# A four-layer graph network on one core: decoder weights joined, W1 applied behind the hyperedge sums, expert gates applied inside the expert loop, buffers at multiples of 64 bytes

**Profile.** The page is one execution under the profiler, slowest core; times in us unless marked ns, Lnnn a source line. Parts: engine busy times, 40 slices in busy tenths (PEclk is TensorE's granted clock), DMA queues, the critical chain, the costliest instruction groups (busy, mean ns, idle before and its releaser), DMA issues.

```text
span 2016.0 us, 34272 instructions
## 1 busy us (share of the span) xinstructions
PE 1792.7 (89%) x9562; PEld 1430.6 (71%) x9563; DVE 887.9 (44%) x2701; ACT 498.4 (25%) x1301; POOL 488.4 (24%) x858
## 2 busy tenths in 40 slices
PE   4888885899989999999999999999997899999730
PEld 2455554788778878888878878877775788888620
DVE  7877663444434421123221147766666122222145
ACT  0144444322223321111111111111111223232252
POOL 1121222211111100000000012236666523333244
PEclk7999997899999999999999999999998899999955
DMA  4288999899778868877778888878875799999931
GB/s 131 61 294 296 326 325 357 296 321 322 262 246 268 267 230 290 292 245 241 238 249 289 289 279 290 291 240 258 265 249 188 236 363 375 376 375 374 344 116 63
DMA packets 279218, 545.14 MB, mean 270 GB/s; under 512 B 18215, under 2 KB 201041, under 8 KB 275921
## 3 DMA queue, kind: packets, MB, share of 16 engines
q1 hardware_dynamic: 269280, 525.30, 78.1%
q0 software_dynamic: 8032, 17.60, 2.3%
q10 hardware_dynamic: 1808, 1.08, 0.2%
HBM read 415.19 MB, written 128.72 MB: 270 GB/s over the span
## 4 chain that ended last, share of the span: by engine, by line
PE 79%; DVE 6%; DMA 4%; issue 3%; DVEq 2%; POOL 2%; SPq 2%; ACT 2%; POOLq 0%; ACTq 0%
PE psum L1075 45%; PE psum L1172 8%; PE psum L562 7%; PE psum L572 7%; PE psum L972 3%; PE psum L969 3%; PE psum L991 2%; PE psum L1154 2%; PE psum L554 1%; SPq L798 1%; POOL route L771 1%; DMA route<-expert_rows_in 1%; DMA counts_src_on_rows<-blk 1%; DMA blk<-counts_src_on_rows 1%; DVE digits L1511 1%
## 5 line engine op out<-in xcount | busy, mean ns | idle before, releaser
L1075 PE MATMUL psum<-xsa,blk 128*128 128x512 f32 x2500 | 640.8, 404 | 11.7 <-DVE xsa L1616 10.1
L1075 PEld LDWEIGHTS psum<-xsa,blk 128*128 128x128 f32 x2500 | 457.3, 189 | 99.1 <-issue 12.7
L1075 PE MATMUL psum<-xsb,blk 128*128 128x512 f32 (+1 forms) x1875 | 415.9, 368 | 3.0 <-DVE G L1585 1.2
L1075 PEld LDWEIGHTS psum<-xsb,blk 128*128 128x128 f32 x1875 | 320.7, 189 | 61.2 <-issue 7.3
L1884 POOL TENSOR_SCALAR ve<-mv 128x1 f32<-128x1 f32 x75 | 16.9, 225 | 790.2 <-DVE mv L1592 790.2
L1477 DVE TENSOR_SCALAR onehots<-counts_scratch 128x348 bf16<-128x348 f16 x464 | 161.2, 373 | 84.8 <-issue 46.1
L969 PE MATMUL psum<-onehots 128*128 128x349 bf16 x464 | 146.7, 316 | 39.1 <-DVE onehots L1482 38.5
L972 PE MATMUL psum<-zrow 128*128 128x512 bf16 x464 | 172.6, 382 | 0.0
L562 PE MATMUL psum<-route,expert_weights 128*128 128x128 f32 x1360 | 171.2, 280 | 0.1
L562 PEld LDWEIGHTS psum<-route,expert_weights 128*128 128x128 f32 x1360 | 161.6, 195 | 1.7 <-DVE route L674 0.5
L572 PE MATMUL psum<-expert_weights,route 128*128 128x256 f32 x672 | 159.4, 380 | 0.0
(11 more groups left out here) (309 smaller groups left out, 2072.5 us busy)
## 6 DMA issues: line engine op xcount, KB each, us to landing
blk<-counts_src_on_rows SPq DMA_DIRECT2D x125, 832.0 KB, 4.8
blk<-counts_src_on_rows SPq DMA_DIRECT2D x125, 768.0 KB, 4.5
expert_weights<-in_L_gnn_w SPq DMA_DIRECT2D x176, 512.0 KB, 6.0
blk<-counts_dst_on_rows SPq DMA_DIRECT2D x50, 832.0 KB, 4.5
counts_dst_on_rows<-band_rows SPq DMA_DIRECT2D x25, 1600.0 KB, 8.1
blk<-counts_dst_on_rows SPq DMA_DIRECT2D x50, 768.0 KB, 4.3
counts_src_on_rows<-blk SPq DMA_DIRECT2D x13, 1600.0 KB, 8.7
counts_src_on_rows<-rblk SPq DMA_DIRECT2D x12, 1600.0 KB, 9.8
```

Source lines behind the costliest of these rows:

```text
L1075: mm = e.matmul(o, blk[n][:, k * P:(k + 1) * P], XS[:, k, :, 0:Fw], start=(k == 0), stop=(k == T - 1 and not own), skip_group_check=True)
```

**Old kernel.**

| what | value |
|---|---|
| median of 3 runs | 2021.26 us (2018.48 to 2024.68) |
| profiled execution: its own time / its span | 2017.82 / 2016.0 us |
| TensorE busy (PE) / weight load (PEld) | 1792.7 us (89%) / 1430.6 us (71%) |
| VectorE (DVE) / ScalarE (ACT) / GpSimd (POOL) | 887.9 (44%) / 498.4 (25%) / 488.4 us (24%) |
| bytes moved | 545.14 MB, 270 GB/s over the span |
| mean granted TensorE clock | 0.953 of full speed |

**Computes.**

```python
x = layernorm(x + L0(x))     # graph convolution with W (256x256), elu
x = layernorm(x + L1(x))     # autoencoder
x = layernorm(x + L2(x))     # hypergraph convolution, twice
x = layernorm(x + L3(x))     # graph convolution, then top-2 mixture of 64 experts, then batch norm

def L1(x):
    h = relu(gcn_conv(x, W_conv, b_conv))        # 256 -> 128, sums over edges
    z = h @ W_lin + b_lin                        # 128 -> 64
    d = relu(z @ W_dec1 + b_dec1)                # 64 -> 128
    return d @ W_dec2 + b_dec2                   # 128 -> 256

def hconv(x, W, b):
    xt = x @ W
    m = segment_sum(xt[src], dst) * Binv         # hyperedge sums
    return segment_sum(m[dst], src) * Dinv + b

def L2(x):
    h = prelu(hconv(x, W1, b1), a)
    return prelu(hconv(h, W2, b2) + x, a)

def L3(x):
    v = m @ W_gc + b_gc + x @ W_res + b_res      # m: normed sums over edges
    y = v + sum over the 2 experts picked of gate * (gelu(v @ w1 + b1) @ w2 + b2)
    return (y - mean(y)) * rsqrt(var(y) + eps) * gamma + beta     # mean and var over nodes
```

**Change tried.**

- Autoencoder: before the sums start, W_lin @ W_dec1 is formed once (with its bias), so that one 128 x 128 matmul stands in each tile for two.
- First hypergraph convolution: the l1 sum no longer multiplies by W1; its normed rows go straight into the sums h1a and h1b, and W1 (step `mid`), its bias, the PReLU and W2 follow h1b.
- Experts: each pick's gate is formed in l3 and scattered beside its id; the expert loop scales by it and adds every finished chunk to a running sum of rows (V2). The mean is then known before the results are loaded back, and the ScalarE scaling, the GpSimd additions and the joint waits go. The results of a node now lie so that a partition's rows are contiguous in HBM.
- Every buffer in SBUF is placed at a multiple of 64 bytes.

```diff
     ybuf = nc.dram_tensor("expert_rows_out", (TOP * NP + NCH * P, F), F32, kind="Internal").ap()
...
 
     with ExitStack() as ctx:
         def sb(name, shape, dt=F32):
-            return ctx.enter_context(nc.sbuf_tensor(name, shape, dt))
+            return ctx.enter_context(nc.sbuf_tensor(name, shape, dt, align_bytes=64))
 
         sems = {}
...
             carry_wait(e)
             for g, (lo, hi) in enumerate(COMBINED):
 
-                e.dma_start(picked_rows[:, lo:hi, :, :].rearrange("p t k f -> p t (k f)"),
-                            ybuf[TOP * lo * P:TOP * hi * P, :].rearrange("(t p k) f -> p t (k f)", t=hi - lo, p=P))\
+                e.dma_start(picked_rows[:, lo:hi, :, :].rearrange("p t k f -> p (t k f)"),
+                            ybuf[0:TOP * NP, :].rearrange("(p r) f -> p (r f)", p=P)[:, TOP * lo * F:TOP * hi * F])\
                     .then_inc(S(f"outs_in{g}"), 16)
             for g in range(len(COMBINED)):
...
                     hidden(c + 1, j + (n + 1) // RING, (n + 1) % RING, 1 - par)
                     rows_out(c, j, n, par)
 
-            for n in range(2):
-                for t in filter(by_tensor, range(T)):
-                    e.wait_ge(S(("combined", "squared")[n]), group_of(t) + 1)
-                    e.matmul(psum[:, n, 0:F], ones[:, :], (X4[:, t, :], picked_rows[:, t, 1, :])[n], start=(t == 0), stop=False)
-                e.wait_ge(S("sums_added"), n + 1)
-                e.matmul(psum[:, n, 0:F], ones[:, :], added[:, n, :], start=False, stop=True).then_inc(S("bn_summed"), 1)
-
-            e.wait_ge(S("bn_diagonal"), 1)
-            e.matmul(psum[:, 2, 0:F], ones[:, :], G2[:, :], start=True, stop=True).then_inc(S("bn_spread"), 1)
-            phase_end(e, "combine")
+            e.wait_ge(S("node_sums"), 1)
+            e.matmul(psum[:, 0, 0:F], ones[:, :], V2[:, :], start=True, stop=True).then_inc(S("bn_summed"), 1)
+            for g, (lo, hi) in enumerate(COMBINED):
+                e.wait_ge(S("squared"), g + 1)
+                for t in range(lo, hi):
+                    mm = e.matmul(psum[:, 1, 0:F], ones[:, :], picked_rows[:, t, 1, :], start=(t == 0), stop=(t == T - 1))
+            mm.then_inc(S("bn_summed"), 1)
+
+            e.wait_ge(S("bn_steps"), 3)
+            e.matmul(psum[:, 2, 0:F], ones[:, :], G2[:, :], start=True, stop=True).then_inc(S("bn_steps"), 1)
...
                     gelu(c + 1, 1 - par)
 
             for g, (lo, hi) in enumerate(COMBINED):
-                e.wait_ge(S(f"outs_in{g}"), 16)
-                for t in range(lo, hi):
-                    for k in range(TOP):
-                        v = picked_rows[:, t, k, :]
-                        e.activation(v, v, ACT.Copy, scale=gate[:, k, t:t + 1]).then_inc(S("picks_scaled"), 1)
-            for g, (lo, hi) in enumerate(COMBINED):
-                e.wait_ge(S("centred"), g + 1)
+                e.wait_ge(S("combined"), g + 1)
                 if hi == T:
 
...
                         .then_inc(S("out_made"), 1)
 
         def dve_moe(e, st):
-            e.tensor_tensor(gap, top_val[:, :, 1], top_val[:, :, 0], ALU.subtract).then_inc(S("top_gap"), 1)
-            st.done(e.tensor_scalar(keep, slot, 0.0, None, ALU.is_ge))
-            e.wait_ge(S("top_exp"), 1)
-            st.done(e.tensor_scalar(gap, gate[:, 1, :], 1.0, None, ALU.add))
-            st.done(e.reciprocal(gate[:, 0, :], gap))
...
             copy_turned(1, 1)
+
+
+            e.wait_ge(S("tile_x4_kept"), past("l3", "x4_kept") + T)
+            st.done(e.tensor_reduce(R2[:, :], X4[:, 0:T - 1, :].rearrange("p t f -> p f t"), AX.X, ALU.add))
+            st.done(e.scalar_tensor_tensor(R2[:, :], X4[:, T - 1, :], valid[:, T - 1:T], R2[:, :], ALU.mult, ALU.add))
+            e.memset(V2[:, :], 0.0).then_inc(S("rows_added"), 1)
             e.wait_ge(S("ids_turned"), 1)
-            e.tensor_copy(pick_of[:, 0:NCH], psum[:, 6, 0:NCH]).then_inc(S("picks_known"), 1)
+            e.tensor_copy(pick_of, psum[:, 6, 0:NCH]).then_inc(S("picks_known"), 1)
+            st.done(e.tensor_copy(gate_of, psum[:, 6, NCH:2 * NCH]))
             turns = e.value_load(nturn[0:1, 0:1], min_val=1, max_val=MAXCH // RING)
             with e.Fori(0, turns) as j:
                 for n in range(RING):
 
                     e.wait_ge(S("hidden_summed"), c + 1)
                     copy_turned(c + 2, par)
+
+                    e.wait_ge(S(f"b2_in{n}"), 16 * j + 16)
+                    carry_wait(e)
+                    e.tensor_scalar(b2s[n], b2s[n], gate_of[:, bass.ds(c, 1)], None, ALU.mult).then_inc(S("bias_scaled"), 1)
+                    e.wait_ge(S("bias_scaled"), c + 1)
                     e.wait_ge(S("chunk_summed"), c + 1)
-                    e.wait_ge(S(f"b2_in{n}"), 16 * j + 16)
                     e.wait_ge(S(f"rows_stored{n}"), 16 * j)
-                    e.tensor_tensor(yout[n], psum[:, 4 + par, 0:F], b2s[n], ALU.add)\
+                    carry_wait(e)
+                    e.scalar_tensor_tensor(yout[n], psum[:, 4 + par, 0:F], gate_of[:, bass.ds(c, 1)], b2s[n], ALU.mult, ALU.add)\
                         .then_inc(S("chunk_made"), 1)
 
-            st.done(e.tensor_scalar(X4[:, T - 1, :], X4[:, T - 1, :], valid[:, T - 1:T], None, ALU.mult))
+                    e.wait_ge(S("rows_added"), c + 1)
+                    e.wait_ge(S("chunk_made"), c + 3)
+                    carry_wait(e)
+                    e.tensor_tensor(V2[:, :], V2[:, :], yout[n], ALU.add).then_inc(S("rows_added"), 1)
+
+            e.wait_ge(S("rows_added"), RING * turns + 1)
+            carry_wait(e)
+            e.tensor_tensor(V2[:, :], V2[:, :], R2[:, :], ALU.add).then_inc(S("node_sums"), 1)
+            e.wait_ge(S("bn_summed"), 1)
+            st.done(e.tensor_scalar(G[:, :], psum[:, 0, 0:F], 1.0 / N, None, ALU.mult))
+
             for g, (lo, hi) in enumerate(COMBINED):
-                e.wait_ge(S("picks_scaled"), TOP * hi)
+                e.tensor_tensor(X4[:, lo:hi, :], X4[:, lo:hi, :], G[:, :].unsqueeze(1).to_broadcast([P, hi - lo, F]), ALU.subtract)\
+                    .then_inc(S("centred"), 1)
+            e.wait_ge(S("centred"), len(COMBINED))
+            for g, (lo, hi) in enumerate(COMBINED):
+                e.wait_ge(S(f"outs_in{g}"), 16)
                 y0, y1 = picked_rows[:, lo:hi, 0, :], picked_rows[:, lo:hi, 1, :]
                 st.done(e.tensor_tensor(y0, y0, y1, ALU.add))
                 e.tensor_tensor(X4[:, lo:hi, :], X4[:, lo:hi, :], y0, ALU.add).then_inc(S("combined"), 1)
             e.wait_ge(S("combined"), len(COMBINED))
-            e.wait_ge(S("bn_summed"), 1)
-            st.done(e.tensor_scalar(G[:, :], psum[:, 0, 0:F], 1.0 / N, None, ALU.mult))
-
-            e.wait_ge(S("sums_added"), 1)
-            for g, (lo, hi) in enumerate(COMBINED):
-                e.tensor_tensor(X4[:, lo:hi, :], X4[:, lo:hi, :], G[:, :].unsqueeze(1).to_broadcast([P, hi - lo, F]), ALU.subtract)\
-                    .then_inc(S("centred"), 1)
-            e.wait_ge(S("centred"), len(COMBINED))
             e.wait_ge(S("bn_summed"), 2)
 
...
                     carry_wait(e)
                     e.indirect_dma_start(out=ybuf, out_offset=bass.IndirectOffsetOnAxis(ap=pick_col[n][:, 0:1], axis=0),
                                          in_=yout[n], in_offset=None).then_inc(S(f"rows_stored{n}"), 16)
-            steps = 0
-            for n in range(2):
-                for t in range(T):
-                    if by_tensor(t):
-                        continue
-                    v = (X4[:, t, :], picked_rows[:, t, 1, :])[n]
-                    e.wait_ge(S(("combined", "squared")[n]), group_of(t) + 1)
-                    carry_wait(e)
-                    if t == 2:
-                        ins = e.tensor_copy(added[:, n, :], v)
-                    else:
-                        ins = e.tensor_tensor(added[:, n, :], added[:, n, :], v, ALU.add)
-                    steps += 1
-                    ins.then_inc(S("pool_steps"), 1)
...
             e.wait_ge(S("degrees_summed"), 1)
             e.matmul(psum[:, 0, 0:2], ones[:, :], totals[:, :], start=True, stop=True).then_inc(S("edges_summed"), 1)
+
+            e.transpose(psum[0:HL, 4, 0:P], wln[:, :], identF[:, :]).then_inc(S("dec_turned"), 1)
+            e.wait_ge(S("dec_joined"), 1)
+            e.matmul(psum[:, 4, P:P + HC], wlnT[:, :], wd1[:, :], start=True, stop=True)
+            e.matmul(psum[:, 4, P + HC:P + HC + 1], wd1[:, :], col["lin"][0:HL, :], start=True, stop=True).then_inc(S("dec_turned"), 1)
...
             def two(t, w):
                 return [(t[:, k, :], w[:, k, :]) for k in range(KF)]
 
+            def mid(i, par):
+                e.wait_ge(S("tile_gT"), past("h1b", "gT") + i + 1)
+                for h in range(KF):
+                    for k in range(KF):
+                        mm = e.matmul(pT2[:, h * P:(h + 1) * P], wh1[:, k, h * P:(h + 1) * P], tT[:, k, :],
...
                 e.matmul(psum[:, 7, NE:2 * NE], onesB[:, :], chosen[par], start=True, stop=True)\
```

(147 more changed lines are left out.)

36 lines of the change are left out of this document (17 added, 19 removed), and 4 rows, old and new, of the table SIGNALS.

**Outcome.** New time over old: 0.9725, so faster.

| | before | after |
|---|---|---|
| median | 2022.64 us (2018.48 to 2024.68) | 1964.56 us (1961.13 to 1975.6) |
| span of the profiled execution | 2016.0 us | 1961.3 us |
| TensorE busy | 1792.7 us | 1768.7 us |
| VectorE busy | 887.9 us | 949.3 us |
| bytes moved | 545.14 MB, 270 GB/s | 545.13 MB, 278 GB/s |

The ratio of after to before is 0.9725, 95% interval 0.9682 to 0.9767: the kernel is 2.7% faster, about 56 us (the medians differ by 58), where 45 were forecast.

What follows compares the result with a forecast made beforehand. The prediction took a chain of single engines to bound the tail and TensorE to bound l1, with block arrival limiting its gain. Sum: 2021 - 32 (tail) - 10 (l1, h1b) - 3 (placement, small steps) = 1976 us, range 1950 to 1994.

Steps and rivals of the forecast that it cites:

- the end: Tail behind the expert loop: the chain of single engines gets shorter, gain about 32 us; the output pass behind it stays.
- l1 and h1b together: l1 gains perhaps 30 to 36 of 46 us, h1b pays 26: net 8 us, and 2 for l1's shorter end.
- the placement: Buffers at 64 bytes: no row has a price; 3 us of gain taken together with dearer small steps in l3.
- the landing of the first results: Tail: the first results land at 1919.5 us; scaling, adding, sums over nodes and a joint wait follow until 1981.2.
- VectorE's two passes over all rows: Tail, behind the first landing: about 2 x 7.84 = 15.7 us, to 1935.
- The variance and its spread: Tail: 7.9 us, the length of the old joint wait which covered them, with 2 us of hand-overs, to 1949.
- The last squares and column sums: Tail, after VectorE's two passes: estimated at 4 us.
- TensorE bounds l1: l1: TensorE busy 133.86 of 140 us, but block arrival keeps a tile from going below about 4.9 us.
- a shorter end of l1: End of l1: 2 us of gain, on top of the net 8 us from l1 and h1b.
- W1 costs h1b what it cost l1: h1b: the W1 matmuls, 26 us in l1, return as step `mid`, so h1b pays 26 us.
- The strongest way to the other side: Expert loop: two more VectorE passes add 84 x 0.85 = 71 us, ending at 2047; expected to hide; slower 0.03.
- dearer small steps: l3: small steps cost more, with no row for the price; taken with the 64-byte placement as 3 us of gain.

Runs made afterwards that it cites:

- the expert part: Kernel before with only the hunks on gates, expert loop and end: 2001.7 us at default places, 1986.3 with a 224-byte pad, 2003.1 at multiples of 64.
- the dense part: Kernel before with only the hunks on W_lin, W_dec1 and W1: 2015.6 us at default places, 2004.6 with a 224-byte pad, 2018.7 at multiples of 64.

**Why the prediction was right, and where a step was off.**

The kernel went from 2022.6 to 1964.6 us (ratio 0.9725, 0.9682 to 0.9767), against a forecast of 1976 in a range of 1950 to 1994. The main cause: the chain at the end, from the last expert chunk to the last output, fell from 112.2 to 73.3 us, and the dense work that left TensorE in l1 gave 45.2 us, of which W1 behind h1b took 24.8 back. The forecast had 32 us for the end and 10 us for l1 and h1b together; both fell short, by 7 and by 10 us, and the 3 us that it took for the placement and 4.6 us lost in the other stretches went the other way. Alone, with the feature arrays placed as in the whole, the expert part gave 36 us (1986.3 against 2022.4) and the dense part 18 us (2004.6 against 2022.4).

- *The end is one chain of single engines, and taking links out of it shortens the kernel by their length.* Right in mechanism; the term was 32 us and measured 38.9. Three sizes in it were off.

  The first is a reading. The forecast took 1919.5 us, 15.7 us after the last eviction, for the landing of the first results, and let VectorE's two passes over all rows, 15.7 us, start there. That was the landing of the second group, of five tiles: ScalarE had begun to scale the first group, of two tiles, at 1915.27 us. In the kernel after, the first group was there 11.6 us after the last eviction; the passes took 17.6 us and ended at 29.2 us instead of 31.4. VectorE's starts on the first three groups, with its wait for each:

```profile
1899.54 0.69 DVE L709 TENSOR_TENSOR expert_weights<-expert_weights 128x512 f32<-128x512 f32 x1 [1.38 <-DMA expert_weights<-expert_rows_out]
...
1902.52 1.49 DVE L709 TENSOR_TENSOR expert_weights<-expert_weights 128x1280 f32<-128x1280 f32 x1 [1.56 <-DMA expert_weights<-expert_rows_out]
...
1906.21 1.76 DVE L709 TENSOR_TENSOR expert_weights<-expert_weights 128x1536 f32<-128x1536 f32 x1 [0.67 <-DMA expert_weights<-expert_rows_out]
```

  Behind the first group VectorE waited 2.2 us for the load, and when the last group landed, at 25.6 us, it still had 3.5 us to do: load and VectorE keep the same pace here, where the forecast had VectorE alone. The second size is the load itself. With a partition's rows contiguous it moved 404 GB/s from 1899.5 to 1913.5 us, against 368 GB/s from 1915.3 to 1931.0 us before, and it was through 25.6 us after the last eviction instead of about 27; the forecast had no term for it, and the layout was not tried by itself. The third is the largest. The variance and its spread were priced by the joint wait that had covered them, 7.9 us and 2 us of hand-overs, but took 3.9 us (1921.85 to 1925.72). Before, VectorE had multiplied by gamma by 1976.2 us and then stood until 1981.2: 5.0 of the 7.9 us were the five engines meeting, not work. The last squares and column sums took 4.7 us where 4 were forecast.

- *TensorE bounds l1, and everything taken from it counts until the blocks' arrival does.* The direction was right and the bound was off, and with it the net of l1 and h1b: 20.4 us where 10 were forecast (8, and 2 for a shorter end of l1, which shows nowhere by itself: l1 became shorter by what TensorE's busy time lost there, 45.0 us). The forecast said that at 265 GB/s with DMA 0.81 busy a tile of 1.6 MB could not go below 4.9 us, so that only 30 to 36 of 46 us would be had. l1 took 116.5 us, 4.7 us for each tile, at 352 GB/s and a share of 0.93. Dividing the rate by the share gives 265/0.81 = 327 GB/s, and that is not a ceiling: the share counts time in which packets are under way, and with TensorE asking sooner the same queues carried more. TensorE's new wait for blocks in l1 came to 5.2 us in all, where the old wait for ScalarE between the two decoder matrices, 5.5 us, had gone. The row for it, from the waits of the kernel after in l1:

```profile
PE psum L1065 <- DMA blk<-counts_src_on_rows: 5.2, 11, 1.0
```

  The page "DMA: Bandwidth & Descriptors" of the Trainium skill, section "Where 436 GB/s comes from", gives about 358 GB/s between HBM and SBUF for a core, as its half of a stack's 716. One core runs here. l1 after, at 352 GB/s, lies just below that share, but the expert loop moved 373 to 377 GB/s in five consecutive slices of 49 us and the load of the results 404, so the share was no ceiling for this core.

- *W1 costs h1b what it cost l1.* 26 us forecast, 24.8 measured. Eight records of 128 x 128 took 23.2/176 = 0.132 us each, 1.05 us for a tile, against 1.03 us for the four of 128 x 256 that left. The longer chain of hand-overs in h1b cost nothing: TensorE was busy for 468 of 472 us there.

- *The strongest way to the other side, that scaling and running sum stand in the expert loop's path and cost 71 us, had to fail by VectorE's idle time.* Right. The loop took 320.6 us instead of 321.3. VectorE's four instructions of a chunk in the kernel after, 1570 to 1888 us:

```profile
L688 DVE SCALAR_TENSOR_TENSOR route<-psum,route 128x256 f32<-128x256 f32 x83 | 40.1, 484 | 181.9 <-PE psum L572 181.9
L694 DVE TENSOR_TENSOR V<-V,route 128x256 f32<-128x256 f32 x82 | 34.9, 426 | 11.0
L659 DVE COPY route<-psum 128x256 f32<-128x256 f32 x82 | 34.3, 419 | 0.9
L683 DVE TENSOR_SCALAR route<-route 128x256 f32<-128x256 f32 x82 | 28.2, 344 | 0.0
```

  They add to 1.67 us of the 3.8 that a chunk takes, and VectorE still waits 181.9 us for TensorE before the eviction.

- *The 64-byte placement and dearer small steps were given 3 us for want of a price.* Not confirmed: the small steps in l3 made it 227.5 us long instead of 226.2, and without the placement the whole change took 1971.3 us (ratio 0.9751, 0.9726 to 0.9776), which overlaps with the change as it is (1964.6 us, 0.9682 to 0.9767); whether the placement is worth anything stays open. What the forecast did not see is that a place has a price at all: the kernel before, with nothing but a 32-byte pad ahead of its feature arrays, took 2038.1 us instead of 2021.4 (1.0091, 1.0067 to 1.0116). Both kernels compared here have these arrays 128 bytes past a multiple of 256, so the effect cancels in the result. Where a part of the change alone moved them, it hid much of the gain: the expert part gave 21 us at one place and 36 at another, the dense part 7 and 18. A multiple of 64 did not protect against it: the parts with all buffers at multiples of 64 took 2003.1 and 2018.7 us.

**What to carry to other kernels.**

A chain of single engines behind the main loop is worth more than its busy times suggest, since joint waits and hand-overs go with the links; sums that could be kept in an engine's idle time inside the loop cost nothing measurable here. A share of busy DMA time does not give the rate that is still to be had: compare with the highest rate that another stage of the same kernel reaches (the expert loop, 373 to 377 GB/s here). A wait that starts a chain may belong to a later group than the first: look when the first one landed. Before judging a part of a change by itself, look whether its new buffers moved the operands of the main matmuls; a stretch that has no changed instruction and is some per cent slower is the sign.

**What was unexpected of the hardware.**

The time of some sums depends on where the feature arrays, TensorE's moving operands, start in SBUF, with no instruction changed. h1a, 25 tiles of 25 matmuls of 512 columns at full clock, by the start of xsa:

| start of xsa, bytes past a multiple of 256 | h1a | kernels |
|---|---|---|
| 128 | 143.5 to 143.9 us | before, after, before with only the decoder matrices joined, the expert or the dense part alone with a 224-byte pad ahead of the arrays |
| 192 | 144.5 us | after without the 64-byte placement |
| 160 | 147.3 to 147.6 us | the expert or the dense part alone, before with a 32-byte pad ahead of the arrays |
| 64 | 147.2 to 147.8 us | the expert or the dense part alone with all buffers at multiples of 64 |

So a tile took 5.74 us (143.5/25) at the best of these places and 5.9 at the worst, 2.6 to 3.0% more, and a multiple of 64 can be among the worst.

Not every sum shows it. With the 32-byte pad ahead of the arrays, the 581 count matmuls of h1a on xsa were busy for 136.2 instead of 132.3 us and the 625 of h2b on xsb for 146.3 instead of 142.4 us; but the 600 of l0 on the same xsa took 163.8 instead of 163.0 us, and the 625 of l3 180.4 instead of 179.7. Between the count matmuls of l0 and l3 stand dense matmuls, in h1a and h2b none; whether that is the reason was not tried. The page "SBUF — State Buffer" of the Trainium skill, section "Operand start alignment", asks that an operand start at a multiple of its element size and adds "This is about legality, not speed"; all places here are legal by it, and they differ in speed. In all runs the count blocks start 128 bytes past a multiple of 256, so these runs do not tell whether the start itself matters or its distance from the weights that are loaded at the same time. That was not tried.
